# A selective-scan kernel on one core: a reordered prologue for the first chunk

## The edit

The first x comes in two halves, and each half is projected by itself into a bank of its own. The weights and biases of the projection keep SyncE's queue, in 6 transfers in place of 11; A, the FFN's bias, weights and alpha, and the second chunk's x are issued by ScalarE's queue. The ternary weights are worked out after the first chunk's `prep`, in buffers (`xs[1]`, `w_ffn`) that the `prep` does not use. GpSimd clears the second B buffer in VectorE's stead. In SyncE's list the store of the first half of u stands between the two `b_load`s, and the `c_load`s stand elsewhere.

```diff
@@ SyncE
-            load_xt(first)
-            sp.wait_ge(S["pad_ok"], 2)
-            for dst, src in ((w_proj[:, :, 0:RANK], ...
...
-                sp.dma_start(dst, src).then_inc(S["w_in"], 16)
-            sp.dma_start(xs[0][BIAS_ROW:BIAS_ROW + 1, 0, :], ffn_b.rearrange("(p m) -> p m", p=1)).then_inc(S["bias_in"], 16)
-            load_xt(first + 1)
+            for q in range(2):
+                if q:
+                    sp.wait_ge(S["pad_ok"], 2)
+                    for dst, src in ((w_proj[:, :, 0:RANK], xproj_t[:, 0:RANK].rearrange("(h p) m -> p h m", p=P)),
+                                     (w_proj[:, :, B_ROW:PROJ], xproj_t[:, RANK:RANK + 2 * N].rearrange("(h p) m -> p h m", p=P))):
+                        sp.dma_start(dst, src).then_inc(S["w_in"], 16)
+                sp.dma_start(xt[0][:, :, q * QL:(q + 1) * QL],
+                             x_t[:, q * QL:(q + 1) * QL].rearrange("(h p) l -> p h l", p=P)).then_inc(S["x_in"] if q == 0 else xt_in[0], 16)
+            for dst, src in ((proj_bias[0:RANK, :], xproj_b[0:RANK].rearrange("(p m) -> p m", m=1)),
+                             (proj_bias[B_ROW:PROJ, :], xproj_b[RANK:RANK + 2 * N].rearrange("(p m) -> p m", m=1)),
                              (dtw[0:RANK, :], dtw_t[:, :]),
+                             (dtw[RANK:RANK + 1, :], dt_b.rearrange("(p m) -> p m", p=1))):
                 sp.dma_start(dst, src).then_inc(S["w_in"], 16)
...
             c_save(first)
             sp.wait_ge(S["zero_ok"], 1)
             b_save(first)
-            for ls in range(2):
-                c_load(first, 0, ls, None)
+            c_load(first, 0, 0, None)
             b_load(first, 0)
+            u_save(first, 0)
             b_load(first, 1)
-            u_save(first, 0)
             u_load(first, 0)
             u_save(first, 1)
+            c_load(first, 0, 1, None)
+            c_load(first, 0, 2, None)
             u_load(first, 1)
-            for ls in range(2, NLS):
-                c_load(first, 0, ls, None)
+            c_load(first, 0, 3, None)
             c_load(first, 1, 0, None)
+            sp.wait_ge(S["zero1_ok"], 1)
@@ GpSimd
+            nc.gpsimd.memset(b_diag[1][:].rearrange("p k l n -> p (k l n)").bitcast(I32), 0).then_inc(S["zero1_ok"], 1)
             first = Chunk(0)
+            pool.wait_ge(S["aneg_ok"], 1)
@@ ScalarE
+            for dst, src, arrived in ((a_neg[:], a_log.rearrange("(h p) n -> p h n", p=P), S["a_in"]),
+                                      (xs[0][BIAS_ROW:BIAS_ROW + 1, 0, :], ffn_b.rearrange("(p m) -> p m", p=1), S["bias_in"]),
+                                      (w_ffn[:], ffn_t.rearrange("(h p) o -> p h o", p=P), S["ffn_in"]),
+                                      (alpha_col[:], alpha.partition_broadcast(P), S["ffn_in"]),
+                                      (xt[1][:], x_t[:, LC:2 * LC].rearrange("(h p) l -> p h l", p=P), xt_in[1])):
+                nc.scalar.dma_start(dst, src).then_inc(arrived, 16)
+            first = Chunk(0)
+            act.wait_ge(S["a_in"], 16)
+            nc.scalar.activation(a_neg[:], a_neg[:], ACT.Exp).then_inc(S["alog_ok"], 1)
             act.wait_ge(S["w_in"], 16 * CONST_DMAS)
-            nc.scalar.activation(e_t[:], w_ffn[:], ACT.Abs, accum_out=w_sum[:, 0:1]).then_inc(S["abs_ok"], 1)
-            nc.scalar.activation(a_neg[:], a_neg[:], ACT.Exp).then_inc(S["alog_ok"], 1)
+            for q in range(2):
+                act.wait_ge(S["proj_ps"], q + 1)
+                nc.scalar.activation(proj[:, q * QL:(q + 1) * QL], misc[q][0:PROJ, 0:QL], ACT.Identity,
+                                     bias=proj_bias[:]).then_inc(S["proj_ok"], 1)
+            for s in range(1, UPC):
+                for place in range(2):
+                    if (s, place) == (4, 1):
+                        act.wait_ge(S["ffn_in"], 32)
+                        nc.scalar.activation(xs[1][:, 0:QT], w_ffn[:], ACT.Abs, accum_out=w_sum[:, 0:1]).then_inc(S["abs_ok"], 1)
+                    prep(first, s, place)
             act.wait_ge(S["aneg_ok"], 1)
             act.wait_ge(S["zero_ok"], 3)
-            first = Chunk(0)
-            for s in range(-EARLY, UPC):
-                if s == 0:
-                    act.wait_ge(S["tern_ok"], 6)
-                for place in range(2):
-                    prep(first, s, place)
...
@@ VectorE
-            nc.vector.memset(b_diag[1][:].rearrange("p k l n -> p (k l n)").bitcast(I32), 0).then_inc(S["zero_ok"], 1)
...
+            first = Chunk(0)
+            for s in range(UPC):
+                for place in range(2):
+                    prep(first, s, place)
+            dve.wait_ge(S["ffn_in"], 32)
             dve.wait_ge(S["sum_ok"], 1)
             nc.vector.tensor_scalar(w_sum[:, 1:2], y[0][:, 0, 0:1], 1.0 / (D * D), 0.7, ALU.mult, ALU.mult).then_inc(S["tern_ok"], 1)
...
-            first = Chunk(0)
-            for s in range(UPC):
-                for place in range(2):
-                    prep(first, s, place)
             add_past(first, 0)
@@ TensorE
             def z_of(c, q):
-                pe.wait_ge(S["proj_ok"], c.times(1, 1))
+                pe.wait_ge(S["proj_ok"], c.times(1, 2) if c.off or q else 1)
...
-            pe.wait_ge(S["abs_ok"], 1)
-            nc.tensor.matmul(y[0][:, 0, 0:1], w_sum[:, 0:1].to_broadcast([P, P]), ones_col[:], start=True, stop=True).then_inc(S["sum_ok"], 1)
             first = Chunk(0)
-            for s in range(-EARLY, UPC):
+            pe.wait_ge(S["w_in"], 16 * CONST_DMAS)
+            for q in range(2):
+                pe.wait_ge(xt_in[0] if q else S["x_in"], 16)
+                for h in range(H):
+                    last = nc.tensor.matmul(misc[q][0:PROJ, 0:QL], w_proj[:, h, :], xt[0][:, h, q * QL:(q + 1) * QL],
+                                            start=(h == 0), stop=(h == H - 1))
+                last.then_inc(S["proj_ps"], 1)
+            for s in range(1, UPC):
                 for place in range(2):
                     prep(first, s, place)
...
             fill(first, 0)
-            pe.wait_ge(S["tern_ok"], 6)
+            project(first + 1, 0)
```

More of the change, by code:

```diff
@@ L184, in selective_scan_ternary_kernel @@
         misc = [pb(f"misc{k}", [P, BANK]) for k in range(2)]
-        names = """w_in bias_in bias_ok bias_set const_ok zero_ok pad_ok abs_ok sum_ok tern_ok alog_ok aneg_ok
-            xt_in c_out b_out b_in stored
+        names = """w_in x_in a_in ffn_in bias_in bias_ok bias_set const_ok zero_ok zero1_ok pad_ok abs_ok sum_ok tern_ok alog_ok aneg_ok
+            c_out b_out b_in stored
             proj_ps b_ps rest_b z_ps u_ps rest_ps x_ps xnt_ps ffn_ps
@@ L194, in selective_scan_ternary_kernel @@
         c_in = [[sem(f"c_in{a}{b}") for b in range(NLS)] for a in range(NG)]
+        xt_in = [sem("xt_in0"), sem("xt_in1")]
         y_sum = [S["y_sum0"], S["y_sum1"]]
         u_out, u_in = [sem("u_out0"), sem("u_out1")], [sem("u_in0"), sem("u_in1")]
-        CONST_DMAS = 11
+        CONST_DMAS = 6
         block = ctx.enter_context(nc.Block())
@@ L210, in load_xt @@
                     sp.wait_ge(S["x_ps"], c.times(1, -1))
-                sp.dma_start(xt[c.par][:], x_t[:, rows(c)].rearrange("(h p) l -> p h l", p=P)).then_inc(S["xt_in"], 16)
+                sp.dma_start(xt[c.par][:], x_t[:, rows(c)].rearrange("(h p) l -> p h l", p=P)).then_inc(xt_in[c.par], 16)
             def c_save(c):
-                sp.wait_ge(S["proj_ok"], c.times(1, 1))
+                sp.wait_ge(S["proj_ok"], c.times(1, 2))
                 sp.dma_start(c_scr[:, bass.ds(c.times(N), N), :].rearrange("s n l -> n s l"),
@@ L305, in _ @@
+            for dst, src in ((proj_bias[0:RANK, :], xproj_b[0:RANK].rearrange("(p m) -> p m", m=1)),
+                             (proj_bias[B_ROW:PROJ, :], xproj_b[RANK:RANK + 2 * N].rearrange("(p m) -> p m", m=1)),
                              (dtw[0:RANK, :], dtw_t[:, :]),
-                             (dtw[RANK:RANK + 1, :], dt_b.rearrange("(p m) -> p m", p=1)),
-                             (a_neg[:], a_log.rearrange("(h p) n -> p h n", p=P)),
-                             (w_ffn[:], ffn_t.rearrange("(h p) o -> p h o", p=P)),
@@ L309, in _ @@
-                             (alpha_col[:], alpha.partition_broadcast(P))):
+                             (dtw[RANK:RANK + 1, :], dt_b.rearrange("(p m) -> p m", p=1))):
                 sp.dma_start(dst, src).then_inc(S["w_in"], 16)
-            sp.dma_start(xs[0][BIAS_ROW:BIAS_ROW + 1, 0, :], ffn_b.rearrange("(p m) -> p m", p=1)).then_inc(S["bias_in"], 16)
-            load_xt(first + 1)
             sp.wait_ge(S["bias_ok"], 2 * PARTS)
@@ L497, in prep @@
                 if (s, place) == (0, 1):
[L498 to L501, removed]
+                    act.wait_ge(S["proj_ps"], c.times(1, 2))
+                    act.wait_ge(S["c_out"], c.times(16))
+                    act.wait_ge(S["z_ps"], c.times(2))
                     nc.scalar.activation(proj[:], misc[0][0:PROJ, :], ACT.Identity,
@@ L539, in copy_y @@
```

(52 more changed lines are left out.)

## What the kernel has to compute

```python
proj = x @ x_proj_w.T + x_proj_b                     # 64 dt columns, 16 B, 16 C
dt_r, Bm, C = split(proj, [64, 80])
dt = softplus(dt_r @ dt_proj_w.T + dt_proj_b)
dA = exp(einsum('bld,dn->bldn', dt, -exp(A_log)))
h[l] = dA[l] * h[l-1] + (dt * x)[l] * Bm[l]          # a scan along the rows, 256 x 16 states
x = layernorm(x + einsum('bldn,bln->bld', h, C))
w = where(w > delta, 1, where(w < -delta, -1, 0)) * alpha   # delta = 0.7 * mean(abs(w))
x = layernorm(x + x @ w.T + bias)
```

## The kernel as it stood

| what | value |
|---|---|
| time, median of 3 runs | 870.59 us (870.29 to 874.12) |
| profiled execution | 871.66 us, span in the trace 869.9 us |
| busy share of the span | PE 82%, VectorE 86%, ScalarE 70%, GpSimd 77% |
| chain that ended last | GpSimd 73%, of which the products of line 393 66%; issue 21% |
| line 393, 256 products | mean 2363 ns |
| first scan of VectorE starts | 49.11 us; the scan of the third unit 63.43 us |
| ScalarE's first wait for the constants ends | 9.17 us |
| matmuls of the first projection (line 890) | start 10.46 us, 3.58 us together |
| DMA share, stretch 15 to 34 us / 34 to 47 us / 47 to 58 us | 0.33 (70 GB/s) / 0.92 (139 GB/s) / 0.95 (132 GB/s) |
| DMA rate while two `c_load`s moved (22.5 to 27 us) | 231 to 285 GB/s |
| the same after 57 us, with four `c_load`s at the head of the queue | 306 to 412 GB/s |

### One profiled run, no edit

The page is one execution under the profiler, slowest core; times in us unless marked ns, Lnnn a source line. Parts: engine busy times, 40 slices in busy tenths (PEclk is TensorE's granted clock), DMA queues, the critical chain, the costliest instruction groups (busy, mean ns, idle before and its releaser), DMA issues.

```text
span 869.9 us, 19794 instructions
## 1 busy us (share of the span) xinstructions
PE 713.0 (82%) x7202; PEld 611.8 (70%) x7202; DVE 745.2 (86%) x968; ACT 612.5 (70%) x1204; POOL 669.5 (77%) x570
## 2 busy tenths in 40 slices
PE   2358889798888979888897979889798988888875
PEld 1147778687777868777786868777687877777763
DVE  6138999998989899999989999998998999899982
ACT  2537677867778786877867687787778777786633
POOL 0027988787888878888887888888787888888971
PEclk8558999999999999999999999999999999999996
DMA  2696959596876949698794968879495877969200
GB/s 70 115 201 150 194 144 170 159 203 161 172 187 146 219 106 196 154 200 171 154 214 97 184 173 187 176 139 221 120 185 146 187 175 143 216 129 197 67 25 25
DMA packets 189061, 136.49 MB, mean 157 GB/s; under 512 B 85218, under 2 KB 168484, under 8 KB 188964
## 3 DMA queue, kind: packets, MB, share of 16 engines
q1 hardware_dynamic: 188964, 135.23, 71.8%
HBM read 111.59 MB, written 23.59 MB: 155 GB/s over the span
## 4 chain that ended last, share of the span: by engine, by line
POOL 73%; issue 21%; DVE 2%; PE 1%; POOLq 1%; ACT 1%; ACTq 0%; DVEq 0%
POOL states L393 66%; POOL past L361 5%; POOL a_first L376 1%; POOL carry L366 1%; PE misc L990 1%; POOLq L392 0%; DVE b_diag L785 0%; DVE b_diag L784 0%; POOLq L360 0%; POOLq L133 0%; PE y L879 0%; PE misc L977 0%; ACT e_t L573 0%; PE misc L988 0%; PE misc L917 0%
## 5 line engine op out<-in xcount | busy, mean ns | idle before, releaser
L678 DVE TENSOR_TENSOR_SCAN states<-decay,dbx 128x1024 f32<-128x1024 f32 x256 | 584.1, 2282 | 83.4 <-PE y L879 50.0
L393 POOL TENSOR_TENSOR states<-states,c_all 128x1024 f32<-128x1024 f32 x256 | 605.0, 2363 | 24.1 <-DVE states L678 5.3
L851 PE MATMUL dbx<-b_diag,u_stack 128*128 128x64 bf16 x4096 | 276.1, 248 | 68.5 <-DVE states L678 50.0
L416 ACT ACTIVATE decay<-dtt,a_neg 128x508 f32<-128x508 f32 x512 | 332.1, 710 | 0.0
L851 PEld LDWEIGHTS dbx<-b_diag,u_stack 128*128 128x128 bf16 x4096 | 245.4, 123 | 100.8 <-DVE states L678 63.7
L879 PE MATMUL y<-ident,states 128*128 128x128 f32 x2048 | 274.0, 278 | 4.5 <-POOL states L393 4.5
L879 PEld LDWEIGHTS y<-ident,states 128*128 128x128 f32 x2048 | 239.0, 144 | 29.8 <-issue 15.7
L361 POOL TENSOR_TENSOR past<-a_first,states 128x8 f32<-128x8 f32 x192 | 41.6, 216 | 110.3 <-DVE states L678 108.1
L551 ACT ACTIVATE rstd<-moments,eps_col 128x2 f32<-128x2 f32 x64 | 18.8, 294 | 81.2 <-DVE moments L745 81.1
L990 PE MATMUL misc<-w_ffn,e_t 128*128 128x256 f32 x256 | 73.9, 412 | 0.0
L917 PE MATMUL misc<-proj,dtw 65*128 65x256 f32 x128 | 38.8, 428 | 29.9 <-ACT b_parts L488 18.3
(11 more groups left out here) (70 smaller groups left out, 567.3 us busy)
## 6 DMA issues: line engine op xcount, KB each, us to landing
c_all<-c_scr SPq DMA_DIRECT2D x128, 512.0 KB, 6.4
u_stack<-u_scr SPq DMA_DIRECT2D x256, 128.0 KB, 6.4
u_scr<-u_parts SPq DMA_DIRECT2D x32, 384.0 KB, 5.4
xt<-in_x_t SPq DMA_DIRECT2D x16, 512.0 KB, 5.7
out_y<-xs SPq DMA_DIRECT2D x32, 256.0 KB, 6.4
b_diag<-b_scr SPq DMA_DIRECT2D x256, 8.0 KB
b_scr<-b_parts SPq DMA_DIRECT2D x16, 128.0 KB, 2.0
c_scr<-proj SPq DMA_DIRECT2D x16, 32.0 KB, 5.4
```

The source lines that it names most:

```text
L393: nc.gpsimd.tensor_tensor(h[:], h[:], c_all[:, g // H, ls], ALU.mult).then_inc(S["prod_ok"], 1)
L416: nc.scalar.activation(decay[g][:, :, j, 1:LS], dtt[c.par][:, h, :].rearrange("p (s l) -> p s l", l=LS)[:, :, 1:LS], ACT.Exp, scale=a_neg[ ...
L678: nc.vector.tensor_tensor_scan(out=states[r][:].rearrange("p g l -> p (g l)"), data0=decay[g][:, ls].rearrange("p g l -> p (g l)"), data1= ...
L851: last = nc.tensor.matmul(dbx[r][:, b, :, k * BL:(k + 1) * BL].rearrange("p g l -> p l g"), u_stack[c.par][:, blk, h * P:(h + 1) * P], b_d ...
```

## Measured

The kernel needs nearly the same time, 0.43% less.

The changed kernel takes 869.20 us (median of 20 runs, 866.04 to 871.57); the kernel before, timed beside it, takes 872.54 us (20 runs, 868.74 to 874.70). The ratio is 0.9957 with a 95% interval of 0.9945 to 0.9969: 3.75 us less (0.0043 x 872.54), where 5.3 us were forecast. (The forecast started from 870.59 us; so the difference is what is compared, and not the 869.20 us.)

A forecast was written before the change was run, and what follows sets the result against it. GpSimd's products bound the kernel from about 66 us at unchanged length; an earlier projection (about 4 us) and earlier store gave 6.6 us, 5.3 us after C loads. From 870.59 us this gave 865.3 us, range 861.8 to 868.8 us.

The forecast's parts named there:

- 5.3 us were forecast: At the third unit's matmuls: start near 52.8 us against 58.06 us before, 5.3 us gained.
- That the start alone moves, and what starts the kernel is the second half of u: GpSimd's products, binding from about 66 us, keep their length; the third unit's matmuls wait for u's second half until 58.06 us.
- The later ternary work: On VectorE: the ternary weights, worked out later, fit into its idle time before the first scan; no size given.
- The constants near 8 us, so the projection 4 us earlier: First chunk: six constants land near 8 us against 9.17 for all eleven; everything behind the projection comes about 4 us earlier.
- The store between the B loads, 2.6 us earlier at the u loads: Store of u's first half issued at 24.5 us, not 33.83; u loads start near 30 us in place of 36.70.
- Of these 6.6 us, only 1.3 us lost to the C loads ahead of the second half: First matmuls near 40.5 us, not 47.12, 6.6 us earlier; with C loads ahead, 5.3 us remain at the third unit.
- the 10.2 us of the second half's loads: Time from issue to matmul of the loads of u's second half, taken over from the kernel before.
- the feared 120 to 140 GB/s: Rival: C loads move at the u loads' rate, take 8 us and eat the gain, 870.5 us; no chance of its own.
- The forecast's 3 us less 1 us: Two C loads (1 MB) take about 3 us at 300 to 400 GB/s, partly hidden in a load's 1 us start.
- 41 us for the store's landing: The store of u's second half lands near 41 us, with two C loads ahead of that half's loads.

## Looking back

### Why the forecast had the direction right and the size too large

The main cause of the gain is the earlier projection. The changed kernel issues the first store of B at 18.50 us in place of 21.39, because ScalarE takes the projection out of PSUM at 11.87 us (first half) in place of 15.07, and TensorE goes on at 13.02 us in place of 15.81. The timelines account for most of these 2.8 us. Two waits behind the ternary weights went, 2.3 us: before, the projection's matmuls began at 10.46 us, 1.29 us after the constants were there (9.17 us), as TensorE first did a sum for those weights, and ScalarE took them out 1.03 us after their end (14.04 us). The copy out of PSUM, some 0.7 us, now runs beside the second half's matmuls. The constants took 0.57 us back, as they came at 9.74 us. No run tried these parts one by one.

With all of the new prologue, but the old order of stores and loads, the kernel saved 2.6 us (ratio 0.9970, 0.9953 to 0.9987) of the 3.75 us (0.9957, 0.9945 to 0.9969) of the whole change. In the profiles the new order of stores and loads cancels itself out: from the first store of B to the matmuls of the third unit, which wait for the second half of u, it took 36.67 us before and 37.23 us after.

| kernel | third unit's matmuls, us | from the first B store | GpSimd's fifth product, us (earlier by) | saved by the ratio, us |
|---|---|---|---|---|
| before | 58.06 | 36.67 | 74.85 | |
| the whole change | 55.73 | 37.23 | 71.50 (3.35) | 3.75 |
| ... with the two C loads behind u's second half | 53.80 | 34.83 | 68.92 (5.93) | 5.3 |
| ... with the store of u's first half put back | 56.43 | 37.50 | 72.21 (2.64) | 2.7 |
| the earlier projection alone | 56.83 | 37.11 | 73.34 (1.51) | 2.6 |
| the whole change, bulk transfers after the constants | 51.65 | 36.49 | 67.88 (6.97) | 6.5 |

(The third column is the third unit's start less the issue of the first B store. The two middle times are of one profile each, the last column of all runs.)

The forecast gave a chance of 0.60 to a gain of more than 0.5%; it was 0.43% (0.31 to 0.55). That 3.75 us came as near to the forecast 5.3 us as they did is in part luck: at the third unit, for which the 5.3 us were worked out, the changed kernel led by 2.33 us. Point by point:

- **That the start alone moves, and what starts the kernel is the second half of u: right in the main.** GpSimd's products take 2361 ns each as before (2363), and over the five changed kernels the lead of the fifth product and the saved time go together, to about 1.1 us. But the part behind the start did not keep its length to less than the gain: in the profiles the lead at the last product differs from that at the fifth by between 2.4 us less and 1.3 us more (3.35 us became 2.74 in the changed kernel). The later ternary work did fit into VectorE's idle time: VectorE had nothing to do for the last 15.14 us before its first scan.
- **The constants near 8 us, so the projection 4 us earlier: mis-sized.** TensorE's wait for the last constant ended at 9.74 us, later than the 9.17 us of the old order, and the gain was 2.89 us. The estimate set six transfers on SyncE's queue against eleven, and their issue did end early (the last was issued at 4.70 us), but it left out what ScalarE's queue now moved at the same time: 0.77 MB of FFN weights and second x, and alpha. With these held back until the constants were there, TensorE began at 6.20 us and the kernel saved 6.5 us against the one before (ratio 0.9926, 0.9902 to 0.9949), 2.7 more than the whole change, though the two intervals just touch. The Trainium skill says under "DMA: Bandwidth & Descriptors", in the section "Issuing engines are not separate DMA queues", that transfers started by different engines run on the same 16 DMA engines and interleave. These two kernels agree: the small transfers of one queue came 3.54 us later with the other queue's bulk beside them, of which 0.18 us is a later issue.
- **The store between the B loads, 2.6 us earlier at the u loads: right at that place** (2.57 us; with the store alone put back, the u loads are issued 2.30 us later, counted from the first B store).
- **Of these 6.6 us, only 1.3 us lost to the C loads ahead of the second half: mis-sized, and the larger error.** 3.1 us were lost between the u loads' issue (5.46 us ahead) and the third unit (2.33 us ahead). The forecast had taken the 10.2 us of the second half's loads as given; with two C loads ahead in the queue they took 12.7 us, with the C loads behind them 10.3 us again, and that kernel saved 5.3 us. The C loads moved at 364 to 437 GB/s, somewhat faster than the 300 to 400 forecast, so the feared 120 to 140 GB/s did not come about. The forecast's 3 us less 1 us were not far from the 2.4 us, but its sum did not carry them whole: 41 us for the store's landing, these 2 us and the 10.2 us make 53.2 us, where it gave 52.8. A further 0.9 us went when the first half's loads, issued directly behind the B loads, took 11.3 us in place of 10.4, which the forecast had left as before.
- **Not forecast: 1.0 us came back later.** In the changed kernel's profile TensorE's granted clock had risen to 1.00 by 67.6 us, before its first sums of states, and eight of these took 1.04 us; in the profile of before it was still 0.50 when they began at 70.27 us, and they took 1.78 us.

Open: why the second half's loads took 11.3 us with C loads ahead and the store put back, but 12.7 us with the store moved, was not tried. That the store's move, without C loads ahead of the second half, is worth 1.8 us (36.67 to 34.83 us) rests on single profiles of two kernels that differ in more than the move. Nor do the whole times settle how the 3.75 us divide between projection and order, since the intervals overlap.

### What to carry to other kernels

When transfers move to a second queue, issue time is saved, but here a bulk transfer issued beside the small ones that the first matmul waits for made these late; hold it back until they are there. In a prologue whose end is one transfer, list ahead of that transfer only what is needed sooner: here the queue would have idled for 1.5 us, and filling it made the transfer's loads 2.4 us longer. Add up a saving at the event that starts the steady part, not at the first one that moves: 5.46 us at a load's issue were 2.33 us at the unit that set the pace.

### What the runs showed of the hardware that was not expected

A lead won in the prologue is not carried unchanged to the end: here TensorE's clock gave 1.0 us at 68 us, and later took 1.8. At 104 us the changed kernel's TensorE waited 2.04 us for a u load, the one of before 1.74 us for the same load at 107 us; the granted clock of the first then fell to 0.50 for some 3 us, that of the other stayed at 1.00. Two groups of matmuls behind the wait took 1.65 and 1.74 us in the changed kernel, and 1.07 and 1.04 us in the one before. The stretches, first of the changed kernel, then of the one before:

```profile
104.00:106.00 2.00, 1.39 (x16) 1.40 (x17) 1.65 (x1) 1.89 (x5) 1.92 (x3) 0.73 0.84 319
106.00:108.00 2.00, 2.00 (x13) 2.00 (x11) 1.50 (x3) 0.00 (x0) 1.92 (x3) 0.50 0.30 110
```

```profile
106.00:108.00 2.00, 0.35 (x7) 0.35 (x8) 2.00 (x4) 1.69 (x5) 1.92 (x3) 1.00 0.91 325
108.00:112.00 4.00, 3.56 (x45) 3.35 (x43) 3.90 (x5) 2.75 (x7) 3.92 (x3) 1.00 0.45 143
```

The lead of GpSimd's products fell there from 3.38 us (the eighteenth, 106.92 against 110.30 us) to 1.58 us (the nineteenth, 111.43 against 113.01 us). The step from the eighteenth to the nineteenth took 2.71 us before and 4.51 us after; in the variants it took 2.70 us with the store put back, and 4.83 to 5.38 us in the other three. So two single profiles, 869.9 and 867.9 us of span, show a difference of 2.0 us where 20 runs each show 3.75 us.
